# Attention of an audio tower: query rows and key columns tiled anew, turned tiles in PSUM banks of their own

## The edit

A step is now one head with one full tile of 128 query rows (48 a turn), or the last 13 query rows of four heads together (3 a turn, with 32 PSUM partitions for each head and queries padded with zeros): 51 steps. Steps are grouped: six heads of one query tile are a group. Keys are turned in four tiles of 128; the last 13 key columns of six heads are copied side by side (TL, 78 columns) and turned in one further transpose a group, an "item" of its own, so that a turn has 62 items. Scores have two PSUM slots, and turned tiles two banks of their own. Scores are issued two steps ahead of the transposes. The row sum comes from a column of ones in the values and no longer from the exponential. At a group's end VectorE copies O out and GpSimd normalises it. LayerNorm uses bn_stats and bn_aggr in place of sums on VectorE and ScalarE. The band travels for six heads of one tile at a time, the order of the transfers is another, and the projections' jobs lie 2 to 13 steps earlier.

The added lines and their surroundings follow; the lines that they replace are those of the same functions above.

```diff
...
+    GROUPS = [("M", 0, i) for i in range(NQ)] + [("T", g, NQ) for g in range(NTG)] + \
+        [("M", 1, i) for i in range(NQ)]
+    STEP = []
+    ITEM = []
+    LAST = []
+    for gi, (kind, a, i) in enumerate(GROUPS):
+        for h in range(NH2 if kind == "M" else 1):
+            STEP.append((gi, h, len(ITEM)))
+            ITEM.append((gi, h, len(STEP) - 1))
+        ITEM.append((gi, None, len(STEP) - 1))
+        LAST.append((len(STEP) - 1, len(ITEM) - 1))
+    STEPS, ITEMS, NG = len(STEP), len(ITEM), len(GROUPS)
...
+        gi, h6, k = STEP[n]
+        kind, a, i = GROUPS[gi]
+        base = slot(n)
+        if n == 0 or n == LAST[NQ - 1][0] + 1:
+            s = stack_in[0 if n == 0 else 1]
             pe.wait_ge(s.sem, s.at(b, 16 * 18 - 1))
+        pe.wait_ge(exped.sem, exped.at(b, n - 2 if n >= 2 else n - 1 - n * 1))
+        if kind == "M":
+            zb = BAND.index(gi)
+            if h6 == 0:
+                z = z_in[zb % 2]
+                pe.wait_ge(z.sem, z.at(b, 16 * (zb // 2) + 15))
+            h, t0 = a * NH2 + h6, 128 * i
+            tile = (zb % 2) * NH2 + h6
+            w0, w1 = max(0, t0 - REL), min(T, t0 + 128 + REL)
+            heads = [(h, QKS[:, Q, h, t0:t0 + 128])]
+        else:
+            if a == 0:
+                pe.wait_ge(zt_in.sem, zt_in.at(b, 16 * PACK - 1))
+                pe.wait_ge(tail_stack.sem, tail_stack.at(b, PACK - 1))
+            t0 = 128 * i
+            tile = 2 * NH2 + a
+            w0, w1 = t0 - REL, T
+            heads = [(h, QZ[:, h, :]) for h in range(PACK * a, PACK * (a + 1))]
...
+        for lo, hi in ((0, min(w1, KT)), (KT, w1)):
+            if lo < hi:
+                for x, (h, q) in enumerate(heads):
+                    nc.tensor.matmul(S[:, base + lo:base + hi], q, QKS[:, KLO, h, lo:hi], start=(x == 0), stop=False)
+                z0 = max(lo, w0)
+                last = nc.tensor.matmul(S[:, base + z0:base + hi], ident[:, :],
+                                        Z[:, tile, z0 - t0 + REL:hi - t0 + REL], start=False, stop=True)
+        for lo, hi in ((w1, KT), (KT, T)):
             if lo >= w1 and lo < hi:
+                h, q = heads[0]
+                last = nc.tensor.matmul(S[:, base + lo:base + hi], q, QKS[:, KHI, h, lo:hi], start=True, stop=True)
         last.then_inc(scored.sem, 1)
...
+    def pe_turn(pe, b, k):
+        gi, h6, n = ITEM[k]
+        pe.wait_ge(lo_ready.sem, lo_ready.at(b, k - 2))
+        if h6 is None:
+            pe.wait_ge(tailed.sem, tailed.at(b, n))
+            last = nc.tensor.transpose(turned_bank(k, TROWS, 128),
+                                       TL[:, gi % 2, :, :].rearrange("p h t -> p (h t)"), ident[:, :])
+        else:
+            pe.wait_ge(exped.sem, exped.at(b, n))
+            for j in range(NK):
+                last = nc.tensor.transpose(turned_bank(k, 128, KT)[:, 128 * j:128 * (j + 1)],
+                                           P[:, n % 3, 128 * j:128 * (j + 1)], ident[:, :])
+        last.then_inc(turned.sem, 1)
+    def pe_weigh(pe, b, k):
+        gi, h6, n = ITEM[k]
+        kind, a, i = GROUPS[gi]
+        s = k % 2
+        if k == 0 or ITEM[k - 1][0] != gi:
+            pe.wait_ge(o_read.sem, o_read.at(b, gi - 1))
+            if gi in (0, NQ):
+                pe.wait_ge(values_split.sem, values_split.at(b, 0 if gi == 0 else 1))
+        pe.wait_ge(lo_ready.sem, lo_ready.at(b, k))
+        if kind == "M" and h6 is not None:
+            h, o = a * NH2 + h6, h6 * VW
+            for j in range(NK):
+                nc.tensor.matmul(O[:, o:o + VW], PTH[:, s, 128 * j:128 * (j + 1)], VS[:, j, h, :],
+                                 start=(h6 == 0 and j == 0), stop=False)
+                last = nc.tensor.matmul(O[:, o:o + 1 + 2 * HD], PTL[:, s, 128 * j:128 * (j + 1)],
+                                        VS[:, j, h, 0:1 + 2 * HD], start=False, stop=False)
+        elif kind == "M":
+            out = O[:, 0:NH2 * VW].rearrange("p (h w) -> p h w", w=VW)
+            vt = VS[0:TROWS, NK, a * NH2:(a + 1) * NH2, :]
+            nc.tensor.matmul(out, PTH[0:TROWS, s, 0:128], vt, start=False, stop=False)
+            last = nc.tensor.matmul(out[:, :, 0:1 + 2 * HD], PTL[0:TROWS, s, 0:128], vt[:, :, 0:1 + 2 * HD],
+                                    start=False, stop=True)
+        else:
+            for x in range(PACK):
+                h, o = PACK * a + x, x * VW
+                if h6 is not None:
+                    for j in range(NK):
+                        c = 128 * j + 32 * x
+                        nc.tensor.matmul(O[0:32, o:o + VW], PTH[:, s, c:c + 32], VS[:, j, h, :],
+                                         start=(x == 0 and j == 0), stop=False)
+                        last = nc.tensor.matmul(O[0:32, o:o + 1 + 2 * HD], PTL[:, s, c:c + 32],
+                                                VS[:, j, h, 0:1 + 2 * HD], start=False, stop=False)
+                else:
+                    c = 32 * x
+                    nc.tensor.matmul(O[0:32, o:o + VW], PTH[0:TROWS, s, c:c + 32], VS[0:TROWS, NK, h, :],
+                                     start=False, stop=False)
+                    last = nc.tensor.matmul(O[0:32, o:o + 1 + 2 * HD], PTL[0:TROWS, s, c:c + 32],
+                                            VS[0:TROWS, NK, h, 0:1 + 2 * HD], start=False, stop=(x == PACK - 1))
         last.then_inc(weighed.sem, 1)
...
     def act_exp(act, b, n):
         act.wait_ge(maxed.sem, maxed.at(b, n))
+        act.wait_ge(tailed.sem, tailed.at(b, n - 3))
+        k = STEP[n - 3][2] if n >= 3 else STEP[STEPS + n - 3][2] - ITEMS
+        act.wait_ge(turned.sem, turned.at(b, k))
+        nc.scalar.activation(P[:, n % 3, :], S[:, slot(n):slot(n) + T], ACT.Exp, bias=nmax[:, n % 3:n % 3 + 1])\
           .then_inc(exped.sem, 1)
+    def item_shape(k):
+        return (TROWS, 128) if ITEM[k][1] is None else (128, KT)
+    def split_high(act, b, k):
+        rows, cols = item_shape(k)
+        act.wait_ge(weighed.sem, weighed.at(b, k - 2))
+        act.wait_ge(turned.sem, turned.at(b, k))
+        nc.scalar.activation(PTH[0:rows, k % 2, 0:cols], turned_bank(k, rows, cols), ACT.Copy, scale=PSCALE)\
+          .then_inc(hi_ready.sem, 1)
+    def split_low(dve, b, k):
+        rows, cols = item_shape(k)
+        dve.wait_ge(hi_ready.sem, hi_ready.at(b, k))
+        nc.vector.scalar_tensor_tensor(PTL[0:rows, k % 2, 0:cols], turned_bank(k, rows, cols), PSCALE,
+                                       PTH[0:rows, k % 2, 0:cols], ALU.mult, ALU.subtract)\
           .then_inc(lo_ready.sem, 1)
...
+    def keep_tail(dve, b, n):
+        gi, h6, k = STEP[n]
+        if h6 == 0:
+            before = LAST[gi - 2][1] if gi >= 2 else LAST[NG - 1 if gi == 0 else NG - 2][1] - ITEMS
+            dve.wait_ge(turned.sem, turned.at(b, before))
+        dve.wait_ge(exped.sem, exped.at(b, n))
+        src = P[:, n % 3, KT:T]
+        if GROUPS[gi][0] == "M":
+            ins = nc.vector.tensor_copy(TL[:, gi % 2, h6, :], src)
+        else:
+            ins = nc.vector.tensor_copy(TL[:, gi % 2, :, :], src.unsqueeze(1).broadcast_to([128, NH2, TAIL]))
+        ins.then_inc(tailed.sem, 1)
+    def o_shape(gi):
+        return (128, NH2) if GROUPS[gi][0] == "M" else (TAIL, PACK)
+    def read_out(dve, b, gi):
+        rows, heads = o_shape(gi)
+        dve.wait_ge(normed.sem, normed.at(b, gi - 2 if gi >= 2 else -1 - gi))
+        dve.wait_ge(weighed.sem, weighed.at(b, LAST[gi][1]))
+        sums = O[0:rows, 0:heads * VW].rearrange("p (h w) -> p h w", w=VW)[:, :, 0:1].rearrange("p h w -> p (h w)")
+        nc.vector.reciprocal(rinv[0:rows, gi % 2, 0:heads], sums)
+        nc.vector.tensor_copy(OR[0:rows, gi % 2, 0:heads, :].rearrange("p h w -> p (h w)"), O[0:rows, 0:heads * VW])\
+          .then_inc(o_read.sem, 1)
+    def normalise(pool, chain, b, gi):
+        rows, heads = o_shape(gi)
+        kind, a, i = GROUPS[gi]
+        pool.wait_ge(o_read.sem, o_read.at(b, gi))
+        if gi == 0:
+            pool.wait_ge(job_free, jobs_before(b) + 3)
+        settle(pool)
+        o = OR[0:rows, gi % 2, 0:heads, :]
+        v = [o[:, :, 1 + q * HD:1 + (q + 1) * HD] for q in range(3)]
+        c0 = a * HALF if kind == "M" else a * PACK * HD
+        out = attn[0:rows, i, c0:c0 + heads * HD].rearrange("p (h d) -> p h d", d=HD)
+        chain(nc.gpsimd.tensor_tensor(v[0], v[0], v[1], ALU.add))
+        chain(nc.gpsimd.tensor_tensor(v[0], v[0], v[2], ALU.add))
+        nc.gpsimd.tensor_tensor(out, v[0], bcast(rinv[0:rows, gi % 2, 0:heads], HD), ALU.mult)\
+          .then_inc(normed.sem, 1)
...
+                store_rows(sp, b, 3)
+                store_tail_rows(sp, b)
+                load_tail_band(sp, b)
                 load_band(sp, b, 2)
+                store_rows(sp, b, 4)
                 if more:
                     sp.wait_ge(hres_ready.sem, hres_ready.at(b, 0))
+                    sp.wait_ge(xn_ready, norm_no(b, 0))
+                    settle(sp)
                     load_tokens(sp, b + 1)
```

(171 more changed lines are left out.)

525 lines of the change are left out of this document (245 added, 280 removed).

## What the kernel has to compute

```python
x_kept = take the int(750 * 0.7) = 525 tokens of highest score, in order of score
h = x_kept
qkv = layernorm(h) @ qkv_w.T + qkv_b          # 12 heads of 16 numbers, T = 525
attn_scores = jnp.einsum('bhtd,bhsd->bhts', q, k)
rel_pos = jnp.clip(rng[None, :] - rng[:, None], -16, 16) + 16
rel_scores = jnp.einsum('bhtd,tsd->bhts', q, rel_pos_emb[rel_pos])
attn = softmax((attn_scores + rel_scores) * 16 ** -0.5, axis=-1)
out = jnp.einsum('bhts,bhsd->bhtd', attn, v)
h = h + (out @ out_w.T + out_b)
h = h + kan(kan(layernorm(h), w1), w2)        # 192 -> 512 -> 192
```

## Baseline

| | before |
|---|---|
| time, median of 3 runs | 2803.98 us (2782.89 to 2817.99) |
| the profiled execution: its own time, its span | 2809.65 us, 2807.9 us |
| PE busy, whole span | 2243.8 us (80%) |
| VectorE (DVE) busy | 2178.8 us (78%) |
| ScalarE (ACT) busy | 1685.1 us (60%) |
| GpSimd (POOL) busy | 351.3 us (13%) |
| 650 to 850 us (inside attention): PE, DVE, ACT busy, granted TensorE clock | 169.7, 144.7, 124.7 us of 200, 0.83 |
| 1450 to 1600 us (last turn): the same | 145.0, 94.0, 76.3 us of 150, 0.56 |

### Profiler output for the unedited kernel

The page is one execution under the profiler, slowest core; times in us unless marked ns, Lnnn a source line. Parts: engine busy times, 40 slices in busy tenths (PEclk is TensorE's granted clock), DMA queues, the critical chain, the costliest instruction groups (busy, mean ns, idle before and its releaser), DMA issues. The chain is left out here.

```text
span 2807.9 us, 50441 instructions
## 1 busy us (share of the span) xinstructions
PE 2243.8 (80%) x18416; PEld 1674.9 (60%) x18416; DVE 2178.8 (78%) x3187; ACT 1685.1 (60%) x3182; POOL 351.3 (13%) x462
## 2 busy tenths in 40 slices
PE   0213297987879797887979949999999999999997
PEld 0213276776767676776768725665665665666665
DVE  6983377776767677776766566999999999999998
ACT  4232266575756666675755455677677667767763
POOL 1324112111212012111210000000010010010000
PEclk9555679697977888796885569999999999999998
DMA  4443625436272625435272130000000000000000
GB/s 126 121 141 89 113 77 125 105 88 129 72 138 86 134 77 120 112 91 124 71 131 77 30 120 1 5 14 9 4 13 8 4 13 8 4 13 8 3 7 13
DMA packets 216610, 184.31 MB, mean 66 GB/s; under 512 B 19781, under 2 KB 212246, under 8 KB 215206
## 3 DMA queue, kind: packets, MB, share of 16 engines
q1 hardware_dynamic: 210289, 176.79, 26.1%
q0 software_dynamic: 4608, 4.66, 0.6%
q10 hardware_dynamic: 1525, 0.31, 0.1%
HBM read 105.74 MB, written 75.93 MB: 65 GB/s over the span
## 5 line engine op out<-in xcount | busy, mean ns | idle before, releaser
L1358 PE MATMUL L<-W2S,E 128*128 128x384 f16 x2112 | 540.9, 334 | 59.2 <-DVE E L1444 42.1
L806 ACT ACTIVATE PTH<-S 105x384 f16<-105x384 f32 (+1 forms) x960 | 333.5, 387 | 385.4 <-PE S L640 380.5
L1360 PE MATMUL L<-W2S,E 128*128 128x192 f16 x2112 | 527.2, 251 | 0.0
L640 PE MATMUL S<-ident,P 128*105 128x128 f32 (+1 forms) x2400 | 445.9, 322 | 77.2 <-ACT P L789 75.5
L836 DVE TENSOR_REDUCE nmax<-S 128x1 f32<-128x525 f32 (+1 forms) x480 | 333.9, 696 | 203.1 <-PE S L628 175.1
L814 DVE SCALAR_TENSOR_TENSOR PTL<-S,PTH 105x640 f16<-105x640 f32 (+1 forms) x480 | 335.5, 699 | 163.7 <-ACT PTH L806 157.7
L640 PEld LDWEIGHTS S<-ident,P 128*105 128x105 f32 (+1 forms) x2400 | 352.8, 209 | 116.6 <-ACT P L789 62.1
L789 ACT ACTIVATE P<-S,nmax 128x525 f32<-128x525 f32 (+1 forms) x480 | 333.7, 695 | 42.3 <-DVE nmax L836 38.4
L1337 PE MATMUL L<-E,W1S 128*128 128x384 f16 x1056 | 346.2, 328 | 13.7 <-DVE E L1444 12.7
L1338 PE MATMUL L<-E,W1S 128*128 128x384 f16 x1056 | 345.9, 328 | 0.0
L1339 PE MATMUL L<-E,W1S 128*128 128x384 f16 x1056 | 345.9, 328 | 0.0
(11 more groups left out here) (200 smaller groups left out, 3756.9 us busy)
## 6 DMA issues: line engine op xcount, KB each, us to landing
skew_dram<-U SPq DMA_DIRECT2D x96, 400.0 KB, 4.5
Z<-skew_dram SPq DMA_DIRECT2D x96, 400.0 KB, 3.4
QKS<-parts_dram SPq DMA_DIRECT2D x288, 98.4 KB, 4.9
parts_dram<-XP SPq DMA_DIRECT2D x24, 590.6 KB, 7.4
ST<-in_L_ffn_w_dram SPq DMA_DIRECT2D x4, 1536.0 KB, 19.1
ST<-in_L_ffn_w_dram SPq DMA_DIRECT2D x2, 3072.0 KB, 17.5
w_dram<-W2S SPq DMA_DIRECT2D x2, 3072.0 KB, 14.2
W2S<-w_dram SPq DMA_DIRECT2D x2, 3072.0 KB, 13.6
```

The source lines that it names most:

```text
L640: last = nc.tensor.transpose(S[0:KB, col:col + m], P[0:m, n % 2, KB * j:KB * (j + 1)], ident[0:m, 0:m])
L806: ins = nc.scalar.activation(turned_tile(PTH, n, m, j0, j1), turned_tile(S, n, m, j0, j1), ACT.Copy, scale=PSCALE)
L1358: nc.tensor.matmul(L2[:, o:o + 2 * D], E[:, m % 2, 0, k, t], w, start=(m == 0 and k == 0), stop=False)
L1360: last = nc.tensor.matmul(L2[:, o + D:o + 2 * D], E[:, m % 2, 1, k, t], W2S[:, :, m * CP + k, 0, :], start=False, stop=last_k)
```

## A guess before measuring

TensorE's in-order program was taken to bound attention: 21 to 27 us a turn saved, less 3 to 6 us more waiting, net 15 to 22 us, 120 to 180 us in all; likeliest 2650 us, range 2570 to 2745 us.

## Measured

Run time went up by 7.1%.

The changed kernel takes 2987.67 us (median of 4 runs, 2971.06 to 3009.59) against 2793.43 us before (median of 4 runs): the ratio is 1.071, with a 95% interval of 1.066 to 1.076. It is slower by 7%, where 2650 us had been forecast.

A forecast was written before the change was run, and what follows sets the result against it.

The forecast's parts named there:

- TensorE's in-order program sets the pace: Attention: TensorE has the largest busy share and runs almost without a gap; a turn takes 160.1 us.
- The gain of the steps themselves: Attention turn: fewer transposes, packed 13-row steps and sums off TensorE's path together save 21 to 27 us.
- one transpose in five less: Full steps: one transpose in five and two small products go; 0.2 to 0.3 us less, 48 times, 10 to 14 us.
- three steps in place of twelve for the 13 rows: Steps of 13 rows: twelve become three at 4 us each; 23 us a turn become 12.
- normalising off TensorE's path: After each head: VectorE's sums, for which TensorE waited, leave its path; no size of its own, within 21 to 27 us.
- 15 to 22 us net: Each turn: 21 to 27 us gained, less 3 to 6 us more waiting; 120 to 180 us in all.
- the sum: Attention turn: 48 steps at 2.45 us, 12 at about 1.9 us, some 12 us of jobs and the wait, 160 us.
- Waits for stack and band: Each turn: stack has nine steps, not eleven, to arrive, second stack follows next band; 3 to 6 us more waiting.
- the way to no gain: All transfers on one queue, GpSimd in order: waits 25 us or more; eight turns of 165 us, about 2840 us.
- The slower side: Whole kernel: slower than before, chance 0.05, against 0.10 for within 2% and 0.85 for faster by over 2%.

## Review

### Why the prediction was wrong

**The main cause.** The changed kernel is slower because its jobs for the neighbouring batch stand behind the wrong work. In a step, ScalarE does an exponential and then reads the result of TensorE's job, and TensorE did that job only behind transposes that wait for this very exponential. So the engines took turns in the 21 steps that hold the jobs for the next batch: 94.0 us a turn, against 42.8 us in the last turn, which has no such jobs. With nothing changed but the job put ahead of the transposes, those steps took 61.9 us and the kernel 2756.84 us in place of 2987.67 us. That is 231 us, more than the whole loss of 194 us against the kernel before. The same fault put into the kernel before, by one step's delay of the jobs, cost it 377 us.

**"TensorE's in-order program sets the pace."** This step failed. It fits the kernel before, where TensorE was busy for 85% of the time inside attention, and was carried over unexamined. The prediction added up TensorE's own work and gave the jobs 12 us a turn of TensorE's time. It never laid the four programs side by side to ask what ScalarE's read of a job stands behind. It could have been seen in the diff: TensorE's loop begins a step with the transposes of that same step, where the old loop did the transposes of the step before, while ScalarE reads in the same step as ever. In the changed kernel TensorE was busy for 137 to 141 us of each 200 us inside attention, against 169 to 173 us before. Three windows of the changed kernel, then the first of the kernel with the jobs first (start:end, length, busy us of PE, PEld, DVE, ACT and POOL, granted clock, DMA share, GB/s):

```profile
650.00:850.00 200.00, 139.97 (x1149) 115.80 (x1150) 103.96 (x241) 79.64 (x143) 38.34 (x76) 0.70 0.34 75
850.00:1050.00 200.00, 137.45 (x1197) 114.65 (x1196) 108.30 (x247) 82.13 (x148) 37.09 (x75) 0.76 0.35 75
1050.00:1250.00 200.00, 141.29 (x1157) 116.83 (x1157) 106.04 (x243) 80.51 (x145) 37.23 (x75) 0.70 0.37 81
```

```profile
650.00:850.00 200.00, 145.02 (x1406) 121.74 (x1407) 130.73 (x302) 94.78 (x171) 50.66 (x105) 0.83 0.43 95
```

**The clock was lower as well.** In the same three windows the granted clock of TensorE was 0.70 to 0.76 in the changed kernel and 0.83 to 0.88 before; with the jobs first it is 0.83 to 0.87. Between its two levels, 1.2 and 2.4 GHz, four transposes in one go took 1.11 or about 0.60 us, and a projection job 2.05 or 1.10 us. In the chain the slow values stand on the path. How much of the 231 us is the clock was not separated. The Trainium skill, "TensorE: Matmul & The Clock Gate", Part 1, says that the throttled state is the default and that activity releases it; these windows agree with it in direction, and the last turn of the kernel before (busy for 154.3 of 160.7 us, at 0.57) doesn't.

**The gain of the steps themselves.** The prediction took 21 to 27 us a turn for one transpose in five less, for three steps in place of twelve for the 13 rows, and for normalising off TensorE's path. In the last turn, where no jobs for a next batch disturb it, there is such a gain: the new attention takes 111.5 us against 160.7 us. A part of that is the clock (0.90 against 0.57). How large a part, the old kernel with its jobs delayed by a step shows: its last turn took 144.8 us at a clock of 0.86 (the columns are those of the windows above):

```profile
1824.20:1969.00 144.80, 116.45 (x1221) 95.84 (x1219) 95.95 (x184) 82.58 (x240) 12.14 (x23) 0.86 0.31 75
```

So by this estimate the steps themselves give about 33 us of the 49 us, and the clock some 16 us. Inside the loop the gain is smaller. With both faults mended (jobs first and the loop written out) a turn takes 148.5 us against 158.2 us: 9.7 us, where 15 to 22 us net were forecast. There the steps with the jobs for the next batch take 60.7 us, and 44.5 us in the same kernel's last turn without them, so these 19 jobs alone cost 16 us, where the sum had 12 us for all 25; what else takes the rest was not found. The whole kernel then takes 2685.55 us, which lies within the range of 2570 to 2745 us that was forecast for the change as it stood, but partly by luck: seven turns give 68 us of it and the last turn alone 51 us (160.7 us against 109.7 us), a third of which is its clock. Which of the three savings gave how much was not measured. The packed steps of 13 rows took 3.2 to 3.8 us there, jobs included, near the 4 us assumed. One reading behind this term was off: a transpose of 13 rows does not cost 0.26 us. That is the mean duration of records that overlap; the 480 of them kept TensorE busy for 69.6 us, 0.145 us each.

**Waits for stack and band.** Forecast were 3 to 6 us more a turn, and as the way to no gain, waits of 25 us or more. TensorE's wait for the band between turns hardly moved: 7.4 to 9.8 us, 8.7 us on the mean, where it was 6.8 to 7.8 us, 7.3 us on the mean. The slower side was reached by a way that the prediction did not name.

**A cost that was not in the sum: the branch.** The changed kernel issues scores two steps ahead, so the wait for the next band now falls ahead of the branch back, and the standstill behind the branch, 9.3 to 11.9 us in two parts, comes on top. Written out without a branch, the kernel with the jobs first gained 71 us; the kernel before gained nothing from the same edit (0.999, 0.995 to 1.002). What the old kernel does at that place is wait for the band, 6.8 to 7.8 us, and a standstill is hidden in that wait: where the band came early, in the old kernel with its jobs delayed by a step, TensorE still stood still for 6.2 to 6.7 us behind each branch back. The Trainium skill, "Runtime: NRT & Kernel Launch", Instruction fetch mechanics, says that code is fetched ahead only in sequence, and that a taken branch to a page that isn't held stalls until it has been fetched. The runs agree: the standstills lie just behind the branch and are gone without it, and in each of the twelve a packet of 16 KB of an instruction queue moves, after whose end TensorE goes on within 1.2 to 1.9 us.

**What stays open.** The steps outside 21 to 41 and the seam take 70 to 73 us in every version of the loop, and 64.6 us in the last turn. Single steps of 4 to 6 us among them (around the third band and the LayerNorm work) were not taken apart.

### What to carry to other kernels

When several in-order engines share a pipelined loop, write down for each step what every engine does in it, and for each wait how many steps ago its partner's work was issued. A side job whose result is read in the step in which it is issued must not stand behind anything that needs the reader's own work of that step; moving the transposes by one step was enough to close such a ring here, and moving one block of code opened it for 231 us. And if a loop's branch costs time, a wait that happens to lie on it hides that time: look at it again whenever work is issued across the seam.

### What the hardware showed that was not expected

The standstill behind the branch depends on other traffic. In the changed kernel, with the stack's 36 transfers a turn, it was 9.3 to 11.9 us (5.4 to 6.0 and 3.5 to 6.0 us); with those transfers left out it was 4.8 to 5.5 us (3.3 to 3.8 and 1.5 to 1.9 us). Half of the stack is issued while the engines come to the branch. The packets of the instruction queues show where the time goes. First the DMA view of one standstill of the changed kernel (711.6 to 717.7 us), then of one without the stack's transfers (1042.6 to 1046.1 us):

```profile
DMA packets 1080, 1.00 MB, mean 163 GB/s; under 512 B 152, under 2 KB 1078, under 8 KB 1078
...
q8 instruction: 1, 0.02, 1.5%
q14 instruction: 1, 0.01, 0.7%
```

```profile
DMA packets 2, 0.02 MB, mean 7 GB/s; under 512 B 0, under 2 KB 0, under 8 KB 0
...
q8 instruction: 1, 0.02, 2.1%
q14 instruction: 1, 0.01, 0.6%
```

In the first part of the standstill the packet of 16 KB began 2.1 to 2.8 us after TensorE had stopped and took 1.5 to 1.6 us; without the stack's transfers it began after 0.7 to 1.2 us and took 0.9 to 1.3 us. In both kernels TensorE went on 1.6 to 1.9 us after its end. So the code's own transfers start later and take longer beside the data. Which engine a packet is for isn't shown; that these are TensorE's is read from their times alone.

Five transposes in one go for a tile with only 13 rows took 0.63 or 1.05 us in the old kernel, against 0.77 or 1.38 us for 128 rows, at the high and at the low clock; a tenth of the rows saved only a fifth to a quarter of the time. And the old last turn, with TensorE busy for 154.3 of 160.7 us, ran at a granted clock of 0.57, lower than the turns before it that had more gaps. So a busy TensorE alone did not bring the full clock in this kernel. Busy time must be read with the clock beside it: where the same turn ran at 0.86, its work kept TensorE busy for only 116.5 of 144.8 us.
